# Probabilities times values on plain fp32 operands in two kinds of attention layer

### Which function is being tuned?

```python
# F
scores = jnp.einsum('bqhd,bkhd->bhqk', q, k) / np.sqrt(HD)
scores = jnp.where(causal[None, None], scores, jnp.finfo(scores.dtype).min)
probs = jax.nn.softmax(scores, axis=-1)
out = jnp.einsum('bhqk,bkhd->bqhd', probs, v).reshape(b, s, H * HD)
# B
w = jax.nn.softmax(scores, axis=-1)          # causal, window, 16 heads
out = jnp.einsum('bhqk,bhkd->bhqd', w, v)
# D
p = jax.nn.softmax(scores, axis=-1)          # causal, 32 heads
y = jnp.einsum('bhqk,bhkd->bhqd', p, v2)
y = y1 - lam * y2
```

### What was edited?

The product takes the probabilities and values as plain fp32 in one matmul. `pt_lo`, the low halves of the values and strips, and VectorE's subtractions that made them are gone; ScalarE's copy alone now signals `pt_ready` and `v_ready`. The loads of the values of a group are one transfer where they were two, and one strip is zeroed and filled where there were two. The diff, cut to its core:

```diff
 # grouped_kv
-                nc.scalar.activation(mem.v_hi[:, t, :], ps[:, 4 + t % 4, :], ACT.Identity).then_inc(v_hi_ready, 1)
+                nc.scalar.activation(mem.v[:, t, :], ps[:, 4 + t % 4, :], ACT.Identity).then_inc(v_ready, 1)
-            for t in range(NT):
-                dve.wait_ge(v_hi_ready, t + 1)
-                nc.vector.tensor_tensor(mem.v_lo[:, t, :], ps[:, 4 + t % 4, :], mem.v_hi[:, t, :].bitcast(F32),
-                                        ALU.subtract).then_inc(v_ready, 1)
 # grouped_attention
-                    for vg, v in ((vg_hi, mem.v_hi), (vg_lo, mem.v_lo)):
-                        sp.dma_start(vg[:, TPB * b:TPB * (b + 1), :].bitcast(F32),
-                                     v[:, TPB * b:TPB * (b + 1), bass.ds(g * P, P)].bitcast(F32)).then_inc(v_in[b], 16)
+                    sp.dma_start(vg[:, TPB * b:TPB * (b + 1), :],
+                                 mem.v[:, TPB * b:TPB * (b + 1), bass.ds(g * P, P)]).then_inc(v_in[b], 16)
-            def save(h, n):
-
-                b, i = n // TPB, n % TPB
-                here = (slice(None), b, slice(0, i + 1), slice(i * P, (i + 1) * P))
-                dve.wait_ge(pt_hi_ready, TILES * h + n + 1)
-                nc.vector.tensor_tensor(pt_lo[here], ps[:, TB + n % 2, 0:keys(n)].rearrange("p (k q) -> p k q", q=P),
-                                        pt_hi[here].bitcast(F32), ALU.subtract).then_inc(pt_ready, 1)
-                    lagging(h, n, LAG + 1, save)
-                nc.scalar.activation(pt_hi[:, b, 0:i + 1, i * P:(i + 1) * P],
+                nc.scalar.activation(pt[:, b, 0:i + 1, i * P:(i + 1) * P],
                                      ps[:, TB + n % 2, 0:keys(n)].rearrange("p (k q) -> p k q", q=P),
-                                     ACT.Identity).then_inc(pt_hi_ready, 1)
+                                     ACT.Identity).then_inc(pt_ready, 1)
-                mm3(nc, ps[:, AB, cols], (vg_hi[:, t, :], vg_lo[:, t, :]), (pt_hi[:, b, j, cols], pt_lo[:, b, j, cols]),
-                    start=j == 0, stop=j == TPB - 1).then_inc(a_done, 1)
+                nc.tensor.matmul(ps[:, AB, cols], vg[:, t, :], pt[:, b, j, cols], start=j == 0, stop=j == TPB - 1,
+                                 skip_group_check=True).then_inc(a_done, 1)
 # narrow_attention: the same for v, strip and pt, and
-                    hi, lo = strip_hi[:, at:at + ROWS], strip_lo[:, at:at + ROWS]
-                    last = mm3(nc, ps[0:ROWS, OB, cols], (hi, lo), (pt_hi[:, h % HDEEP, j, cols], pt_lo[:, h % HDEEP, j, cols]),
-                               start=False, stop=final)
-                    last.then_inc(pv_done, 1)
+                    T.matmul(ps[0:ROWS, OB, cols], strip[:, at:at + ROWS], pt[:, h % HDEEP, j, cols],
+                             start=False, stop=final, skip_group_check=True).then_inc(pv_done, 1)
```

More of the change, by code:

```diff
@@ L710, in grouped_kv @@
         k_done, k_turned, k_ready = st.sem("k_done"), st.sem("k_turned"), st.sem("k_ready")
-        v_done, v_hi_ready, v_ready = st.sem("v_done"), st.sem("v_hi_ready"), st.sem("v_ready")
+        v_done, v_ready = st.sem("v_done"), st.sem("v_ready")
         def load(sp):
@@ L802, in grouped_attention @@
         crossed = st.sb("crossed", [P, SEQ])
-        vg_hi = st.sb("vg_hi", [P, NT, P], F32R)
-        vg_lo = st.sb("vg_lo", [P, NT, P], F32R)
+        vg = st.sb("vg", [P, NT, P])
         prob = st.sb("prob", [P, SDEEP, SEQ])
-        pt_hi = st.sb("pt_hi", [P, BATCH, TPB, SEQ], F32R)
-        pt_lo = st.sb("pt_lo", [P, BATCH, TPB, SEQ], F32R)
+        pt = st.sb("pt", [P, BATCH, TPB, SEQ])
         shift = st.sb("shift", [P, SDEEP, 1])
@@ L815, in grouped_attention @@
         share_ready, p_normed, t_done = st.sem("share_ready"), st.sem("p_normed"), st.sem("t_done")
-        pt_hi_ready, pt_ready = st.sem("pt_hi_ready"), st.sem("pt_ready")
+        pt_ready = st.sem("pt_ready")
         a_done, a_saved = st.sem("a_done"), st.sem("a_saved")
@@ L965, in _ @@
             heads(dve, head)
-            remaining((1, shares), (LAG + 1, save))
+            remaining((1, shares))
         @block.scalar
@@ L1053, in product @@
                     pe.wait_ge(pt_ready, TILES * h + n + TPB)
-                    pe.wait_ge(v_in[b], 32 * (h // REP + 1))
+                    pe.wait_ge(v_in[b], 16 * (h // REP + 1))
                     if begun(h, n, 1):
@@ L1216, in grouped_attention_layer @@
             mem.kt = kv.sb("kt", [P, KV, TOK])
-            mem.v_hi = kv.sb("v_hi", [P, NT, KV * P], F32R)
-            mem.v_lo = kv.sb("v_lo", [P, NT, KV * P], F32R)
+            mem.v = kv.sb("v", [P, NT, KV * P])
             mem.causal = core.causal
@@ L1534, in narrow_attention @@
         w_lo = mem.sb("w_lo", [P, DC, TAU * (RHO + 1), P], F32R)
-        v_hi = mem.sb("v_hi", [P, NT, shape.kv, W], F32R)
-        v_lo = mem.sb("v_lo", [P, NT, shape.kv, W], F32R)
+        v = mem.sb("v", [P, NT, shape.kv, W])
         y = mem.sb("y", [ROWS, TURNS, TOK])
@@ L1604, in _ @@
                     act.wait_ge(v_done, t + 1)
-                    nc.scalar.activation(v_hi[:, t, :, :], ps[:, t % 4, 0:VW].rearrange("p (h d) -> p h d", d=W),
-                                         ACT.Identity).then_inc(v_hi_ready, 1)
+                    nc.scalar.activation(v[:, t, :, :], ps[:, t % 4, 0:VW].rearrange("p (h d) -> p h d", d=W),
+                                         ACT.Identity).then_inc(v_ready, 1)
                 if wlam_d is not None:
@@ L1619, in _ @@
                     nc.vector.tensor_tensor(lo, src, hi.bitcast(F32), ALU.subtract).then_inc(lo_ready, 1)
[L1620 to L1623, removed]
             @block.tensor
@@ L1653, in narrow_attention @@
             q = st.sb("q", [P, TILES, TOK], F32R)
-            strip_hi = st.sb("strip_hi", [P, ZEROS + NT * SLOTS * STRIP], F32R)
-            strip_lo = st.sb("strip_lo", [P, ZEROS + NT * SLOTS * STRIP], F32R)
+            strip = st.sb("strip", [P, ZEROS + NT * SLOTS * STRIP])
             prob = st.sb("prob", [P, PDEEP, SEQ])
-            pt_hi = st.sb("pt_hi", [P, HDEEP, TPB, SEQ], F32R)
-            pt_lo = st.sb("pt_lo", [P, HDEEP, TPB, SEQ], F32R)
+            pt = st.sb("pt", [P, HDEEP, TPB, SEQ])
             shift = st.sb("shift", [P, SDEEP, 1])
@@ L1795, in save @@
                         act.wait_ge(pv_done, NP * turn + n - HDEEP * TPB + 1)
-                    nc.scalar.activation(pt_hi[:, h % HDEEP, k0:i + 1, i * P:(i + 1) * P],
+                    nc.scalar.activation(pt[:, h % HDEEP, k0:i + 1, i * P:(i + 1) * P],
                                          ps[:, TB + n % 2, 0:keys].rearrange("p (k q) -> p k q", q=P),
-                                         ACT.Identity).then_inc(pt_hi_ready, 1)
+                                         ACT.Identity).then_inc(pt_ready, 1)
                 def emit(turn, last):
@@ L1817, in _ @@
                 V.tensor_scalar(row[:, :], row[:, :], W, None, ALU.bitwise_and)
-                for strip in (strip_hi, strip_lo):
-                    V.memset(strip[:, :].bitcast(F32), 0.0)
+                V.memset(strip[:, :], 0.0)
                 settle(dve)
@@ L1840, in strips @@
                     kv = SLOTS * turn if shape.keys_each else 0
[L1841 to L1846, removed]
+                    slots = strip[:, ZEROS:].rearrange("p (t s d) -> p t s d", t=NT, s=SLOTS)
+                    V.tensor_scalar(slots[:, TPB * b:TPB * (b + 1), :, 0:W],
+                                    v[:, TPB * b:TPB * (b + 1), bass.ds(kv, SLOTS), :],
+                                    1.0, None, ALU.mult).then_inc(strip_ready, 1)
                 def maximum(turn, n):
@@ L1860, in shares @@
                     V.reciprocal(share[:, n % PDEEP, :], total[:, n % PDEEP, :]).then_inc(share_ready, 1)
[L1862 to L1869, removed]
                 def finish(turn, n):
@@ L1881, in emit @@
                     for n in range(NP):
-                        lagging(turn, n, LAG + 1, save)
                         maximum(turn, n)
@@ L1894, in _ @@
                     give(projection(0, 0, j), 0, 0, j)
-                turns(dve, emit, lambda: remaining((1, shares), (LAG + 1, save), (OUT, finish)))
+                turns(dve, emit, lambda: remaining((1, shares), (OUT, finish)))
             @block.tensor
```

### What did one profiled run look like?

How to read it: one execution, slowest core, us unless ns; L and a number is a source line. 1 busy time by engine, 2 the same in 40 slices (tenths; PEclk the granted TensorE clock), 3 DMA queues, 4 the chain that set the end, 5 groups by cost and what they waited for, 6 DMA issues and landing times. The chain is left out here.

```text
span 2836.1 us, 46531 instructions
## 1 busy us (share of the span) xinstructions
PE 2491.0 (88%) x13895; PEld 1951.3 (69%) x13895; DVE 1708.7 (60%) x4354; ACT 1330.7 (47%) x3562; POOL 648.1 (23%) x865
## 2 busy tenths in 40 slices
PE   3699988999799869999899979999999669999985
PEld 2466666888667756666688857777777446767763
DVE  6798856444556578885644444555554546666664
ACT  1255543333256425554333346676665326655651
POOL 0133341111034223334011100000002204444431
PEclk6799998999779879999899989999999889999997
DMA  0100001110000010000111000000000000000001
GB/s 22 43 25 22 22 30 60 45 44 30 13 12 5 14 31 25 22 22 30 60 45 44 30 23 12 12 11 11 30 0 23 21 30 12 12 2 12 1 1 36
DMA packets 75954, 67.06 MB, mean 24 GB/s; under 512 B 8708, under 2 KB 66088, under 8 KB 75816
## 3 DMA queue, kind: packets, MB, share of 16 engines
q1 hardware_dynamic: 75816, 65.43, 7.3%
HBM read 51.52 MB, written 1.05 MB: 19 GB/s over the span
## 5 line engine op out<-in xcount | busy, mean ns | idle before, releaser
L1755 POOL TENSOR_TENSOR prob<-prob,share 128x256 f32<-128x256 f32 (+3 forms) x384 | 253.7, 666 | 366.7 <-DVE share L1860 366.6
L1868 DVE TENSOR_TENSOR pt_lo<-ps,pt_hi 128x256 fp32r<-128x256 f32 (+3 forms) x384 | 174.3, 454 | 168.1 <-ACT pt_hi L1796 163.6
L889 POOL TENSOR_TENSOR prob<-prob,share 128x128 f32<-128x128 f32 (+3 forms) x256 | 184.3, 720 | 356.7 <-DVE share L934 356.2
L1796 ACT ACTIVATE pt_hi<-ps 128x256 fp32r<-128x256 f32 (+3 forms) x384 | 157.6, 410 | 216.8 <-PE ps L1942 213.9
L1420 DVE TENSOR_TENSOR prod<-gated,ps 128x512 f32<-128x512 f32 x128 | 87.9, 686 | 280.8 <-ACT gated L1341 279.5
L1341 ACT ACTIVATE gated<-ps 128x512 f32<-128x512 f32 x128 | 76.6, 598 | 361.8 <-PE ps L38 361.8
L36 PE MATMUL ps<-xt_hi,up_hi 128*128 128x512 f32 x512 | 206.0, 402 | 0.0
L37 PE MATMUL ps<-xt_hi,up_lo 128*128 128x512 f32 x512 | 205.5, 401 | 0.0
L38 PE MATMUL ps<-xt_lo,up_hi 128*128 128x512 f32 x512 | 205.0, 400 | 0.0
L991 ACT ACTIVATE pt_hi<-ps 128x128 fp32r<-128x128 f32 (+3 forms) x256 | 112.4, 439 | 189.1 <-PE ps L1046 189.1
L1853 DVE TENSOR_REDUCE shift<-ps 128x1 f32<-128x256 f32 (+3 forms) x384 | 172.6, 450 | 41.4 <-PE ps L1932 40.2
(11 more groups left out here) (415 smaller groups left out, 7105.3 us busy)
## 6 DMA issues: line engine op xcount, KB each, us to landing
raw<-in_L_ffn_w SPq DMA_DIRECT2D x48, 512.0 KB, 4.0
at<-in_L_ffn_wq SPq DMA_DIRECT2D x32, 128.0 KB, 2.2
vg_hi<-v_hi SPq DMA_DIRECT2D x16, 256.0 KB, 2.7
vg_lo<-v_lo SPq DMA_DIRECT2D x16, 256.0 KB, 2.9
late<-in_L_ffn_wo SPq DMA_DIRECT2D x2, 1536.0 KB, 7.2
raw<-in_L_attn_a_Wq SPq DMA_DIRECT2D x8, 256.0 KB, 2.6
raw<-in_L_attn_a_Wk SPq DMA_DIRECT2D x8, 256.0 KB, 3.2
raw<-in_L_attn_a_Wv SPq DMA_DIRECT2D x8, 256.0 KB, 3.4
```

The source lines that it names most:

```text
L889: nc.gpsimd.tensor_tensor(prob[:, d, 0:keys(n)], prob[:, d, 0:keys(n)], share[:, d, :].to_broadcast([P, keys(n)]), ALU.mult).then_inc(p_no ...
L1755: nc.gpsimd.tensor_tensor(prob[:, d, 0:keys], prob[:, d, 0:keys], share[:, d, :].to_broadcast([P, keys]), ALU.mult).then_inc(p_normed, 1)
L1796: nc.scalar.activation(pt_hi[:, h % HDEEP, k0:i + 1, i * P:(i + 1) * P], ps[:, TB + n % 2, 0:keys].rearrange("p (k q) -> p k q", q=P), ACT ...
L1868: V.tensor_tensor(pt_lo[here], ps[:, TB + n % 2, 0:keys].rearrange("p (k q) -> p k q", q=P), pt_hi[here].bitcast(F32), ALU.subtract).then_ ...
```

### What were the times without the change?

| what | before |
|---|---|
| median of 3 runs | 2828.68 us (2828.31 to 2864.83) |
| profiled execution, span of its instructions | 2836.1 us (its own time is not among the three given) |
| mean granted TensorE clock | 0.930 |
| TensorE matmul (PE) busy | 2491.0 us, 88% |
| VectorE (DVE) busy | 1708.7 us, 60% |
| ScalarE (ACT) busy | 1330.7 us, 47% |
| GpSimd (POOL) busy | 648.1 us, 23% |

### What was predicted before the run?

TensorE was taken to bound the four attention loops; savings of 78 us in the grouped and 102 us in the narrow ones made 180 us, so 2829 - 180 = about 2650 us, range 2605 to 2710 us.

### Did it help?

Slower: a run takes 1.6% more time than it did.

The changed kernel takes 2882.30 us (median of 4 runs, 2880.77 to 2885.23), the kernel before beside it 2834.97 us (4 runs). The ratio is 1.0163, with a 95% interval of 1.0107 to 1.0220: it is slower, by some 47 us, where some 180 us less had been forecast. Whether it is slower by more than 2%, these runs leave open. In 25 further runs beside the experiments the kernel before had a median of 2840.98 us (2819.84 to 2869.80); the ratios of the experiments are taken to these.

The account below looks back on a forecast made before the run.

Parts of the forecast that it names:

- TensorE's time for the products sets the pace in the four loops: Four attention loops: TensorE is the limit, busy 64.36 of 70 us in a grouped stretch; narrow products wait 1.2 us.
- a plain fp32 product costs 713 ns and three passes cost 1019 ns: Grouped loops: plain price read from the scores, 182.5/256 = 713 ns; three passes 260.9/256 = 1019 ns.
- the forecast saving: Products of probabilities and values: 78 us less in the grouped loops, 102 us or a little more in the narrow ones.
- the narrower products of B would gain a little more: Narrow loops: 384 products fall to at most 274 us, saving 102 us or a little more, a third being narrower.
- VectorE would not become the next limit: Four loops: pt_lo subtractions (174 + 125 us) leave the path from transpose to product, putting VectorE well below TensorE.
- a lower granted clock is the way to a slower kernel: Four loops: clock falls to 0.75, some 910 us stretch by a third, about 2950 us; chance 0.03 slower by over 2%.

### Why was the prediction wrong?

The forecast was 180 us less, and the time became 47 us more (2834.97 to 2882.30 us, ratio 1.0163). The main cause of the loss is the narrow layer B, whose loop took 43 us more; the loops of D and F took 15 and 7 us more, and the work ahead of the loops 19 us less. The gain did not come because a plain fp32 product is not cheaper for TensorE than its three passes.

- **That TensorE's time for the products sets the pace in the four loops: right, in the grouped loops in part.** With the product cut to a single fp32r pass, and everything else as after the change, the kernel took 2643.43 us, 239 us less. Of some 47 us less in its products, a grouped loop kept 35 to 36.
- **That a plain fp32 product costs 713 ns and three passes cost 1019 ns: wrong, and this is the step that failed.** Both came from busy times of groups by line. Where two records of one line overlap, the time is counted once; where records of three lines overlap, it is counted in each of the lines. So the three passes (lines 36, 37 and 38) carried their overlaps as cost, and the plain pair did not. From the start of a product to the start of the next matmul, grouped products took 68.0 us per loop, 531 ns each, before, and 75.3 us, 588 ns each, after. For 512 columns the three passes took 0.81 us and the plain product 0.96. So the forecast saving, 78 us in the grouped loops and 102 us in the narrow ones, never existed. In D the products went from 141.5 to 153.1 us.
- **That the narrower products of B would gain a little more: wrong, and B is the main cause of the measured loss.** Its loop went from 173.6 to 216.6 us, 22.7 us of that in the products. With B alone back on three passes the kernel took 2840.51 us (ratio to the kernel before 0.9991, interval 0.9953 to 1.0029), as fast as before. B's products have weights of only 64 columns. With plain fp32 their loads started 148 ns after the start of the matmul ahead, together with the product, where they had started after 2 ns; the loads of the 128-column transposes behind them were late too. When the same products were made 128 columns wide, with the added half zero, a step went from 1.09 to 0.86 us, the loop fell to 184.2 us and the kernel to 2842.51 us. The three passes had made 0.72 us a step. Of the 0.14 us left over them, the wider weights cost a part: three passes over 256 columns took 386 ns with weights of 64 columns and 442 ns with 128, the plain product with 128 took 487 ns.
- **That VectorE would not become the next limit: right, but less work for it shortened no loop either.** It lost 49 us of work in each grouped loop, and these loops became 3 to 4 us longer. TensorE's waits ahead of the grouped products, which the shorter path from transpose to product might have cut, hardly changed: 40.6 us before, 39.5 us after. The smaller work ahead of the loops did give back up to 19 us.
- **That a lower granted clock is the way to a slower kernel: wrong.** The clock in the four loops was 0.99, 0.92, 0.99 and 0.99 before and 1.00, 0.90, 0.99 and 0.98 after, nearly all at the 2.4 GHz level; most of the slower end came from the 64-column weights in B. The stretches at the 1.2 GHz level at the start of B (26.6 us of the loop before, 42.1 after) and D (10 and 17 us) are part of their loss. A plain product of B with 256 columns took 1046 ns at that level and 577 ns at 2.4 GHz; by these the longer stretches are worth some 7 us in B and 3 in D, an estimate. No run shows that the change made them longer.

The Trainium skill says in "Perfetto Trace Analysis", section "Identifying the Most-Contended Engine", that the busy share of matmuls is not a good measure of how close a kernel is to roofline, because matmuls are pipelined. That they overlap, the trace shows: the groups of the kernel before add to 4117 us of busy PE in 2836 us.

The Trainium skill's "TensorEngine Tiling (Array Packing)" says in "Key Properties" that a change of tiling mode drains the engine, and in "When to Use Tiling" that 64 weight columns go with two column tiles. For plain fp32 the late loads fit this (148 ns after the start of the matmul ahead). For the fp32r passes of 64 columns the trace does not show it (2 ns). Which tiling mode a matmul ran in, no record here says.

### What carries over to other kernels?

Price a matmul by the time from its start to the next matmul's start in the timeline; never add or compare busy times of groups that follow one another on TensorE, as helper lines split what one line merges. Before a product goes from three fp32r passes to plain fp32, compare per shape: here, with weights of 128 columns, products of 128 columns gained (282 to 221 ns in F), and those of 256 (438 to 487 ns), 384 (612 to 701) and 512 (803 to 962) lost. Look at the weight loads too: a plain fp32 matmul with 64 weight columns between ones of 128 lost 0.37 us a step here, and padding it with zero columns won 0.23 us of that back.

### What did the runs show of the hardware?

- A plain fp32 matmul leaves two records. With 512 columns and weights of 128, at the 2.4 GHz level, the first takes 485 ns to the start of the second (533 after a wait) and the second 429 ns to the start of the next matmul: 914 to 962 ns. Of three fp32r passes the first takes 317 to 337 ns and each further one 231 to 236: 782 to 803 ns. So the pair costs more than three fp32r passes and, with 231 ns for one more, less than four, an estimate.
- Weights of 64 columns: the load for a plain fp32 product starts 148 ns after the start of the bf16 matmul of the causal mask ahead of it, and the load of the transposes behind it 307 ns after the start of the second record of 256 columns; with 128 columns both loads mostly start 2 ns after. The fp32r passes of 64 columns show 2 and 3 ns. Why fp32r is spared was not tried. Plain fp32 is not alone: the matmuls that clear B's output bank, bf16 with weights of 64 columns, started its load 147 to 148 ns after the mask matmul in four of its eight places in the changed kernel, and the load of the 32-row scores starts some 200 ns after the start of the 128-row transposes ahead of them in every kernel here.
- A product of fp32r passes is cheaper with 64 weight columns than with 128 (47.2 against 57.5 us for the products of B; 386 against 442 ns for one of 256 columns at the 2.4 GHz level), and a plain one dearer (69.9 against 57.7 us; 577 against 487 ns).
